# A fused decoder layer on eight cores: group 0's gate product in two halves, the load queue reordered, tokens scaled by TensorE, a shorter polynomial

### What does this kernel compute?

```python
h = x * rsqrt(mean(x * x) + EPS) * norm_w              # x is already layer-normed
proj = einsum('bsd,od->bso', h, in_proj_w)
gate, hBC, dt = proj[..., :8192], proj[..., 8192:18432], proj[..., 18432:]
hBC = silu(causal_conv(hBC, conv_w, conv_b))           # 4 taps
hid, B, C = ...                                        # 128 heads of 64; 8 groups, state 128
dt = softplus(dt + dt_bias);  A = -exp(A_log)
# scan over the sequence: decay exp(cumsum(A * dt)), states from B and hid * dt, read with C
y = (Y_diag + Y_off) + Dp * hid
yg = y * silu(gate)
y = groupnorm(yg) * gnorm_w                            # 8 groups of 1024 channels
out = residual + y @ out_proj_w.T
```

### What does the change do?

- The gate product of group 0 is cut: its blocks 0 and 1 stay in slot 1, blocks 2 and 3 are multiplied at the start of group 1, ahead of the turn of group 0's last duo.
- SyncE's queue: the step-size weights `wdt` go second (they were third on ScalarE's queue), gate blocks 2 and 3 go behind group 0's last hidden weights and group 1's B and C weights, and B and C of group 2 as well as parts of the gate, hidden and output loads are interleaved anew.
- VectorE only subtracts the mean (`xc`); ScalarE makes a diagonal matrix of the scales, and TensorE turns and scales by one product with it, where it had a transpose of scaled tokens.
- The polynomial has 4 terms with fitted coefficients, so 3 steps on VectorE in place of 5.
- 36 warm-up products in place of 50. `exp_a`, `neg_a`, the halving of the convolution table, the split of tile 1 and `quant_scales` stand later in their engines' programs.

```diff
--- before.py
+++ after.py
@@ -27,7 +27,7 @@
 GROUPS = 8
 LAST = GROUPS - 1
 WARM_UP = 44
-FIRST_WARM_UP = 50
+FIRST_WARM_UP = 36
 SECOND_WARM_UP = 12
 GCH = 1024
 PAIRS = GCH // P
@@ -50,6 +50,7 @@
 ROUND = float(2 ** 23)
 MID = 128.0
 MINUS = -1e30
+ATANH = (0.33333208142790355, 0.2001076362138231, 0.1400090260932672, 0.14005993539252168)
 
 F32 = mybir.dt.float32
 F32R = mybir.dt.float32r
@@ -135,7 +136,8 @@
         early = [top[0]]
         xt = put("xt", [P, 2, D_MODEL])
         ln = put("ln", [P, 2, D_MODEL])
-        hs = put("hs", [P, 2, D_MODEL])
+        xc = put("xc", [P, 2, D_MODEL])
+        rms_diag = put("rms_diag", [P, 2, P])
         wdt = put("wdt", [P, D_MODEL])
         dt_abs = put("dt_abs", [P, WIN])
         recip = put("recip", [P, WIN])
@@ -240,13 +242,13 @@
             "zero_osum", "ident", "ident_bf", "pair0", "pair1", "pair2", "upper", "causal0", "causal1",
             "scale0", "scale1", "rstd", "residual"))
         vec_pre = Steps(sem("vec_pre"), (
-            "stats0", "aggr0", "ms0", "stats1", "aggr1", "ms1", "var", "hs0", "hs1", "ln1",
+            "stats0", "aggr0", "ms0", "stats1", "aggr1", "ms1", "xc0", "xc1", "var", "ln1",
             "hf2", "hf3", "hlo0", "hlo1",
-            "ex2", "recip", "z", "p11", "p9", "p7", "p5", "p3", "log1p",
+            "ex2", "recip", "z", "p3", "p2", "p1", "log1p",
             "dt", "acs_old", "acs_own", "f0", "f1"))
         act_pre = Steps(sem("act_pre"), (
-            "warm", "exp_a", "neg_a", "hf0", "hf1", "hhi0", "hhi1", "conv_half", "abs", "ex", "dtx", "zsq", "p13",
-            "ac", "dt_twice", "fex", "acs_twice", "eacs_twice", "tab_f0", "tab_f1", "tab_f2", "tab_c0", "tab_c1", "tab_c2", "tab_c3", "tab_c4", "tab_c5"))
+            "warm", "diag0", "diag1", "hf0", "hf1", "hhi0", "hhi1", "abs", "ex", "conv_half", "dtx", "zsq", "p4",
+            "exp_a", "neg_a", "ac", "dt_twice", "fex", "acs_twice", "eacs_twice", "tab_f0", "tab_f1", "tab_f2", "tab_c0", "tab_c1", "tab_c2", "tab_c3", "tab_c4", "tab_c5"))
         pe_pre = Steps(sem("pe_pre"), ("turn_h0", "turn_h1", "dt", "rows", "tables"))
 
         w_hi_made = sem("w_hi_made")
@@ -359,8 +361,11 @@
 
             def load_wo(g):
 
-                first = 0 if g == 0 else 4 * g + QRAW - 4
-                for n in range(first, min(4 * (g + 1) + QRAW - 4, 4 * GROUPS)):
+                first = 4 * g + QRAW - 4
+                wo_blocks(first, min(first + 4, 4 * GROUPS))
+
+            def wo_blocks(first, end):
+                for n in range(first, end):
 
                     past(sp, out_made, n - QRAW + 1)
                     sp.dma_start(wo_raw[:, n % QRAW], w_out[n]).then_inc(wo_in[n % QRAW], 16)
@@ -373,39 +378,45 @@
                     sp.dma_start(rows[b * OWN:(b + 1) * OWN, g % 2], src).then_inc(rows_in[g % 2], 16)
 
             sp.dma_start(xt[:, 0], x_win[0:P]).then_inc(x_in[0], 16)
+            sp.dma_start(wdt[:], w_dt).then_inc(wdt_in, 16)
             sp.dma_start(bc_raw[:, 0, 0], w_bc[0, :, 0]).then_inc(bc_in[0], 16)
             load_hid(0, 0)
             sp.dma_start(bc_raw[:, 0, 1], w_bc[0, :, 1]).then_inc(first_c_in, 16)
             load_hid(0, 1)
             gate_blocks(0, KT // 2)
             load_hid(0, 2)
-            gate_blocks(KT // 2, KT)
             load_hid(0, 3)
             sp.dma_start(gn_all[:], gn_tab).then_inc(late_tabs_in, 16)
             for b in range(2):
                 sp.dma_start(d_all[b * OWN:(b + 1) * OWN], d_tab[b:b + 1].to_broadcast([OWN, GROUPS, HB])
                              ).then_inc(late_tabs_in, 16)
             load_bc(1)
+            gate_blocks(KT // 2, KT)
             load_hid(1, 0)
             load_hid(1, 1)
-            gate_blocks(KT, QRAW)
             load_hid(1, 2)
+            gate_blocks(KT, QRAW + 2)
             load_hid(1, 3)
-            load_gate(1)
-            load_wo(0)
+            load_bc(2)
+            wo_blocks(0, 2)
 
             sp.wait_ge(rows_out, 16)
             load_rows(1)
+            wo_blocks(2, QRAW)
+            load_hid(2, 0)
+            gate_blocks(QRAW + 2, QRAW + KT)
+            load_hid(2, 1)
             for g in range(1, GROUPS + 1):
                 if has(g) and g > 1:
                     load_gate(g)
-                if has(g + 1):
+                if has(g + 1) and g > 1:
                     load_hid(g + 1, 0)
                     load_hid(g + 1, 1)
                 if g > 1:
                     load_wo(g - 1)
                 if has(g + 1):
-                    load_bc(g + 1)
+                    if g > 1:
+                        load_bc(g + 1)
                     load_hid(g + 1, 2)
                     load_hid(g + 1, 3)
                     load_rows(g + 1)
@@ -532,7 +543,6 @@
         def _(act):
             act.dma_start(xt[:, 1], x_win[P:2 * P]).then_inc(x_in[1], 16)
             act.dma_start(small[:], small_tab).then_inc(small_in, 16)
-            act.dma_start(wdt[:], w_dt).then_inc(wdt_in, 16)
             act.dma_start(dead_row[:], dead_in).then_inc(dead_row_in, 16)
 
             act.wait_ge(*pool_pre.until("half"))
@@ -552,10 +562,12 @@
                     high_part(n)
 
 
+            act.wait_ge(*pool_pre.until("ident"))
+            for b in range(2):
+                act.wait_ge(*pool_pre.until(f"scale{b}"))
+                act_pre.did(nc.scalar.activation(rms_diag[:, b, :], ident[:], ACT.Copy, scale=rms[:, b:b + 1]),
+                            f"diag{b}")
             act.wait_ge(small_in, 16)
-            act_pre.did(nc.scalar.activation(exp_a[:], alog, ACT.Exp), "exp_a")
-            act.wait_ge(*act_pre.until("exp_a"))
-            act_pre.did(nc.scalar.activation(neg_a[:], exp_a[:], ACT.Copy, scale=-1.0), "neg_a")
             act.wait_ge(*pe_pre.until("turn_h0"))
             for k in range(2):
                 act_pre.did(nc.scalar.activation(h_f[:, k, :], ps_t[0][:, k * WIN:(k + 1) * WIN], ACT.Copy,
@@ -567,8 +579,6 @@
                     act.wait_ge(*vec_pre.until("hf3"))
                 act_pre.did(nc.scalar.activation(h_hi[:, 2 * j:2 * j + 2, :], h_f[:, 2 * j:2 * j + 2, :], ACT.Copy),
                             f"hhi{j}")
-            act_pre.did(nc.scalar.activation(conv_flat, conv_flat, ACT.Copy, scale=0.5), "conv_half")
-            high_part(1)
 
             def tap(g, i, k):
 
@@ -636,6 +646,8 @@
                 act_pre.did(nc.scalar.activation(dt_abs[:], ps_o[:, 0:WIN], ACT.Abs, bias=dtb), "abs")
                 act.wait_ge(*act_pre.until("abs"))
                 act_pre.did(nc.scalar.activation(ex, dt_abs[:], ACT.Exp, scale=-1.0), "ex")
+                high_part(1)
+                act_pre.did(nc.scalar.activation(conv_flat, conv_flat, ACT.Copy, scale=0.5), "conv_half")
                 high_part(2)
                 act_pre.did(nc.scalar.activation(dtx, ps_o[:, 0:WIN], ACT.Relu, bias=dtb), "dtx")
 
@@ -644,11 +656,15 @@
                 act.wait_ge(*vec_pre.until("z"))
                 act_pre.did(nc.scalar.activation(zsq, z, ACT.Square), "zsq")
                 act.wait_ge(*act_pre.until("zsq"))
-                act_pre.did(nc.scalar.activation(poly[:], zsq, ACT.Copy, scale=1.0 / 13), "p13")
+                act_pre.did(nc.scalar.activation(poly[:], zsq, ACT.Copy, scale=ATANH[3]), "p4")
+                act_pre.did(nc.scalar.activation(exp_a[:], alog, ACT.Exp), "exp_a")
+                act.wait_ge(*act_pre.until("exp_a"))
+                act_pre.did(nc.scalar.activation(neg_a[:], exp_a[:], ACT.Copy, scale=-1.0), "neg_a")
 
             def step_falls():
 
                 act.wait_ge(*vec_pre.until("dt"))
+                act.wait_ge(*act_pre.until("neg_a"))
                 act_pre.did(nc.scalar.activation(ac_h[:], dt_h[:], ACT.Copy, scale=neg_a[:, 0:1]), "ac")
                 act_pre.did(nc.scalar.activation(colsrc[:, 1], dt_h[:, HIST:WIN].unsqueeze(1).to_broadcast([P, 2, OWN]),
                                                  ACT.Copy), "dt_twice")
@@ -756,10 +772,12 @@
             keep_warm(ps_g, FIRST_WARM_UP)
             pe.wait_ge(*pool_pre.until("ident"))
             for b in range(2):
-                pe.wait_ge(*vec_pre.until(f"hs{b}"))
+                pe.wait_ge(*vec_pre.until(f"xc{b}"))
+                pe.wait_ge(*act_pre.until(f"diag{b}"))
                 for k in range(KT):
                     at = (k % 2) * WIN + b * P
-                    ins = nc.tensor.transpose(ps_t[k // 2][:, at:at + P], hs[:, b, k * P:(k + 1) * P], ident[:])
+                    ins = nc.tensor.matmul(ps_t[k // 2][:, at:at + P], xc[:, b, k * P:(k + 1) * P], rms_diag[:, b, :],
+                                           start=True, stop=True)
                     if b and k % 2:
                         pe_pre.did(ins, f"turn_h{k // 2}")
 
@@ -891,10 +909,10 @@
                                                start=True, stop=True)
                 ins.then_inc(ydiag_made, 1)
 
-            def project_gate(g):
+            def project_gate(g, parts=range(KT)):
 
                 past(pe, gate_made, g)
```

(26 more changed lines are left out.)

### Where does the old version spend its time?

One profiled execution on the slowest core, in us unless ns is written; L12 is line 12 of the kernel. 1 busy time (PEld: TensorE's weight loads), 2 busy tenths in 40 slices (PEclk: granted clock), 3 DMA queues, 4 the chain that ended last, 5 costly groups with the idle time before them and its releaser, 6 DMA issues.

```text
span 258.8 us, 5454 instructions; the slowest of 8 cores (253.7 to 258.8 us)
## 1 busy us (share of the span) xinstructions
PE 244.2 (94%) x1945; PEld 182.3 (70%) x1945; DVE 201.5 (78%) x517; ACT 135.6 (52%) x284; POOL 136.9 (53%) x139
## 2 busy tenths in 40 slices
PE   4895996999999999999999999999999999997994
PEld 4680996895769596859687868876896679553432
DVE  3879399789769977897879796989699769977372
ACT  2574378446644674477447764577347634531021
POOL 6458164847473838382856287437745574540100
PEclk9998899899999999999999999999999999999999
DMA  6999999995999499959999999579986280034000
GB/s 136 328 335 332 329 342 313 307 302 215 306 269 316 89 336 308 294 129 298 346 296 268 324 301 335 203 194 335 314 256 197 56 316 7 0 92 153 0 0 23
DMA packets 17932, 60.18 MB, mean 233 GB/s; under 512 B 2513, under 2 KB 2898, under 8 KB 17650
## 3 DMA queue, kind: packets, MB, share of 16 engines
q1 hardware_dynamic: 17248, 59.00, 72.5%
q10 hardware_dynamic: 658, 0.84, 1.4%
HBM read 59.66 MB, written 0.16 MB: 231 GB/s over the span
## 4 chain that ended last, share of the span: by engine, by line
PE 86%; DMA 7%; SPq 2%; DVE 2%; issue 1%; ACT 1%; DVEq 0%; ACTq 0%
PE ps_p L745 14%; PE ps_p L746 13%; PE ps_p L747 13%; PE ps_g L901 10%; PE ps_o L943 10%; DMA gate_raw<-in_w_gate 7%; PE ps_t L859 6%; PE ps_s L877 4%; PE ps_d L889 3%; PE ps_p L788 2%; PE ps_t L836 2%; PE ps_o L958 1%; PE ps_t L911 1%; SPq L358 1%; PE ps_g L943 1%; DVE cacc L1153 1%
## 5 line engine op out<-in xcount | busy, mean ns | idle before, releaser
L462 POOL TENSOR_TENSOR w_lo<-hid_raw,w_hi 128x512 fp32r<-128x512 f32 x64 | 81.2, 1290 | 79.2 <-ACT w_hi L548 79.2
L1153 DVE SCALAR_TENSOR_TENSOR cacc<-ps_p,small,cacc 128x255 f32<-128x255 f32 (+2 forms) x240 | 92.3, 453 | 30.5 <-ACT cacc L583 29.7
L745 PE MATMUL ps_p<-h_hi,w_hi 128*128 128x256 f32 x288 | 86.0, 299 | 0.0
L746 PE MATMUL ps_p<-h_hi,w_lo 128*128 128x256 f32 x288 | 82.2, 285 | 0.0
L747 PE MATMUL ps_p<-h_lo,w_hi 128*128 128x256 f32 x288 | 82.0, 285 | 0.0
L583 ACT ACTIVATE cacc<-ps_p,small 128x256 f32<-128x256 f32 x80 | 39.2, 541 | 44.1 <-PE ps_p L747 43.6
L745 PEld LDWEIGHTS ps_p<-h_hi,w_hi 128*128 128x128 f32 x288 | 55.9, 194 | 2.2 <-DVE hid L1177 1.6
L746 PEld LDWEIGHTS ps_p<-h_hi,w_lo 128*128 128x128 f32 x288 | 56.0, 194 | 0.0
L747 PEld LDWEIGHTS ps_p<-h_lo,w_hi 128*128 128x128 f32 x288 | 55.9, 194 | 0.0
L591 ACT ACTIVATE ps_p<-cacc 128x512 f32<-128x512 f32 (+1 forms) x40 | 22.8, 570 | 47.7 <-DVE cacc L1153 47.7
L548 ACT ACTIVATE w_hi<-hid_raw 128x512 fp32r<-128x512 f32 x64 | 36.7, 625 | 0.0
(11 more groups left out here) (197 smaller groups left out, 277.9 us busy)
## 6 DMA issues: line engine op xcount, KB each, us to landing
hid_raw<-in_w_hid SPq DMA_DIRECT2D x32, 512.0 KB, 10.8
gate_raw<-in_w_gate SPq DMA_DIRECT2D x32, 512.0 KB, 7.7
wo_raw<-in_w_out SPq DMA_DIRECT2D x32, 512.0 KB, 6.5
bc_raw<-in_w_bc SPq DMA_DIRECT2D x7, 512.0 KB, 10.6
rows<-acs_rows SPq DMA_DIRECT2D x14, 128.0 KB, 10.2
ctx_raw<-in_ctx SPq DMA_DIRECT2D x1, 1024.0 KB, 12.2
wup<-in_w_up SPq DMA_DIRECT2D x1, 1024.0 KB, 12.2
bc_raw<-in_w_bc SPq DMA_DIRECT2D x2, 256.0 KB, 8.4
```

The lines of the kernel that those rows point to most:

```text
L462: nc.gpsimd.tensor_tensor(w_lo[:, n % WRING, :], raw_of(n)[0], w_hi[:, n % WRING, :].bitcast(F32), ALU.subtract).then_inc(w_lo_made, 1)
L745: nc.tensor.matmul(dst, hi, h_hi[:, k, :], start=first, stop=False)
L746: nc.tensor.matmul(dst, lo, h_hi[:, k, :], start=False, stop=False)
L1153: nc.vector.scalar_tensor_tensor(out=dst, in0=seen, scalar=conv_all[:, g, c, TAPS - 1 - j:TAPS - j], in1=dst, op0=ALU.mult, op1=ALU.add).t ...
```

### How long did it take before?

| | |
|---|---|
| time, median of 3 runs | 258.48 us (256.8 to 258.86) |
| profiled execution: time / span of its slowest core | 260.51 us / 258.8 us |
| spans of the 8 cores | 253.7 to 258.8 us |
| mean granted TensorE clock, cores 0 and 2 | 0.987, 1.000 |
| core 0 busy: TensorE, VectorE, GpSimd, ScalarE | 94%, 78%, 53%, 52% |
| bytes moved | 60.18 MB, 233 GB/s over the span |

### What happened to the run time?

The edit saved 0.61% of the run time.

| | before | after |
|---|---|---|
| time, median of 20 runs | 258.57 us | 256.85 us |
| ratio after / before, 95% interval | | 0.9939 (0.9921 to 0.9958) |
| profiled execution: time | 260.51 us | 257.21 us |
| profiled execution: spans of the 8 cores | 253.7 to 258.8 us | 251.0 to 254.5 us |

So the change is worth 0.6%, or 1.7 us, where 4.8 us were forecast. Three runs gave the first median of before (258.48 us), twenty gave 258.57.

What follows compares the result with a forecast made beforehand. TensorE was taken to bound the kernel past 50 us, and a VectorE chain the head. Slowest core: 258.5 - 2.2 (clean-core gain) - about 2.6 (losses of disturbed cores only) = 253.7 us, range 251.0 to 257.0 us.

Steps and rivals of the forecast that it cites:

- The head is what can move; behind 50 us nothing changes.: Past 50 us TensorE is busy throughout and untouched; only the first 50 us, where it stands still, can move the end.
- Deferring half of the gate product fills the 1.9 us wait, but alone gives nothing, since TensorE then waits for the silu of an earlier slot.: Group 0's last duo: about 2.4 us of gate product fills the 1.9 us wait for VectorE; alone it gains nothing.
- Two polynomial steps of 0.41 us count.: VectorE in the head: two polynomial steps fewer, 0.41 us each, shorten the limiting chain by 0.8 us.
- VectorE's 13.44 of 14 busy us: Core 2, 28 to 42 us: VectorE is busy 13.44 of 14 us, so the head there is a VectorE chain.
- A clean core gains 2.2 us.: Core without gate-weight waits or lost clock: 0.8 + 0.8 us shorter chain and some 0.5 us of VectorE gaps, about 2.2 us.
- Earlier weights, earlier turning and 14 fewer warm-up products start the projections 0.8 us sooner.: Start of the head: earlier step-size weights, earlier turning and fewer warm-up products start the projections about 0.8 us sooner.
- The strongest way to the slow side is a clock that falls behind the scattered waits of group 0.: Group 0: silu waits and held-back gate loads lower the clock on more cores, 3 us or more, about 260 us; slower 0.05.
- The slowest core sheds another 2.6 us that only disturbed cores lose.: Slowest core's head: most of 2.7 us of gate-weight waits and part of 3.3 us of lost clock go, about 2.6 us.

### Why the forecast of 253.7 us missed 256.85 us

**The main cause of the outcome.** Two things are added up in the 0.6%. In group 0 the change works: the stretch from the first projection to the first product of the old states falls from 30.5 to 31.5 us on clean cores (no wait for gate weights, no fall of the clock) to 29.0 to 29.6 us, and the 209.7 us behind it are untouched. In the head, ahead of the first projection, it takes part of that back on the cores that set the end. The 36 warm-up products end at about 7.3 us. A core whose tokens land late then idles 1.0 us and more, and where the full clock hadn't come by then its turn ran at the low level, 3.7 us against 2.04 us: on the two slow cores the trace has its first clock record at full speed at 12.4 and 12.0 us, on a late core with a fast turn at 7.2 us. With 50 warm-up products and all else as changed the kernel took 255.6 us, 1.5% under the kernel before (ratio 0.9852, interval 0.982 to 0.9884), against 0.9939 (0.9921 to 0.9958) with 36, and no core's turn took more than 2.34 us. So of the 1.5% that the change could have gained, 0.9 points went into this one constant; the two ratios come from separate comparisons with the kernel before, and with their intervals about half is what can be said. The changed kernel shows the same by itself: in 17 of 19 timings its slowest core had 254.3 us or more, and the two without such a core took 254.98 and 255.22 us.

**Step by step.**

- *The head is what can move; behind 50 us nothing changes.* Right: from the first product of the old states to the end, every core of both kernels took 209.7 to 209.8 us.
- *Deferring half of the gate product fills the 1.9 us wait, but alone gives nothing, since TensorE then waits for the silu of an earlier slot.* Right, and now shown: with the split and the new queue alone the 1.9 us wait was gone and 1.7 to 2.0 us appeared in front of slot 3 on every core. The moved half, put at about 2.4 us, took 1.94 us.
- *Two polynomial steps of 0.41 us count.* Right in size: with five steps put back into the changed kernel that same wait in front of slot 3 was 1.37 us, with three 0.44 us. But they count only with the split. With the whole change except the split and its queue order, the time was level with before (ratio 1.0009, interval 0.9969 to 1.005) and the 1.9 us wait was unchanged, because it is the latency of one slot and not an accumulated backlog. I had read VectorE's 13.44 of 14 busy us as a chain that any saving shortens; the saving showed only after the split had moved the wait to a place where the polynomial lies ahead of it.
- *A clean core gains 2.2 us.* About right: the fastest core of a timing had 253.8 us in the median before (13 timings of another comparison) and 251.4 us after (19), 2.4 us less.
- *Earlier weights, earlier turning and 14 fewer warm-up products start the projections 0.8 us sooner.* This step failed. It holds on the cores with early tokens, which started at 13.0 to 13.7 us before and at 12.0 to 12.9 us after. It fails where it counts: the two late cores that set the end started at 15.14 and 15.03 us, and late cores of the kernel before at 13.9 to 15.6 us. The fewer warm-up products stood in the sum as a saving, and what they cost on a core that waits for its tokens at the low clock wasn't in it.
- *The strongest way to the slow side is a clock that falls behind the scattered waits of group 0.* With the split and the queue alone it did fall there on two cores (a granted clock of 0.50 for 3.4 us), but in the profiled execution of the whole change no core has a recorded fall in group 0. In all 24 timings of the kernel before, the slowest core had a mean granted clock of 0.996 or less, in 17 of 19 of the changed kernel 0.999 or more. What the two slowest cores lost in the profiled execution, they lost ahead of the first projection and ahead of their first clock record, a stretch for which the profile reads 1.00.
- *The slowest core sheds another 2.6 us that only disturbed cores lose.* This term was mis-sized, and it is the other half of the miss. The profiled execution of before took 260.51 us, 1.9 us more than the median of 258.57. Its slowest core (258.8 us, with 2.7 us of waiting for gate weights and a low clock twice) was not the usual one: over 13 executions the slowest core had 257.0 us in the median. Taking the losses of that core off the median time counted time that isn't there in most executions. What the slowest core did gain was 257.0 to 254.7 us in the medians, 2.3 us, no more than the fastest. Even with 50 warm-up products it gained 257.3 to 253.9 us, 3.4 us, where the fastest gained 2.25 us (254.1 to 251.85), so by estimate some 1.2 us were to be had from this term in place of 2.6.

**The rival explanation** for the slow turn was its form, a turn that the trace lists as 16 instructions in place of 8. With the transposes put back, and 36 warm-up products kept, the kernel took 257.47 us (ratio 0.995, interval 0.9922 to 0.9978), no better than the whole change. One late core ran the turn, the second warm-up and the step-size products all at half rate, and another lost the clock again for 6.8 us behind its turn. With 50 warm-up products and the new turn every turn took 2.0 to 2.3 us. The form is not the cause. What it is worth by itself isn't shown, since the transposes weren't run with 50 products.

**What stays open.** Idle time alone doesn't decide whether a late core falls behind: with 36 products idle times of 1.00 and 1.16 us came with slow turns, and 1.18 and 1.34 us on other cores with fast ones. The clock records settle a part of it. In the four traces with 36 products seven cores made the turn at half rate. All seven had no clock record at full speed yet when the warm-up ended and then idled for 0.71 to 1.51 us, and it came only at 11.5 to 15.9 us; no core that had it by the end of the warm-up was slow in the turn. But four others without it saw it come in the pause, within 0.6 us. Why it comes at 5.9 us on one core and at 9.3 us on another that was kept busy, no run shows. Time less the span of the slowest core is 1.7 us in the kernel before, 2.1 us in the median of the changed one and 1.7 us again with 50 warm-up products, so 0.4 us of the time lie outside what the spans show. What the wdt load in its new place is worth by itself wasn't tried.

### What carries over to other kernels?

Warm-up work must last until TensorE is at its full clock, or until the data are there, on the latest core and not on the usual one: the metric is the slowest core. Fourteen products that cost an early core at most 1.5 us (50 took up to 5.51 us, 36 up to 4.02) kept late cores from losing 1.7 us in the turn. A granted clock of 1.00 ahead of the first clock record says nothing; compare the durations of equal instructions. A wait can be the latency of a stage or a backlog; before pricing a saving, ask which, and where the wait goes if work is moved into it, since moving work and shortening the chain may each give nothing and together give all. And a term that only the profiled execution's slowest core shows must be weighed by how far that execution lies above the median before it is taken off the median.

### What did the runs show of the hardware?

- TensorE starts at the low level. On core 2 of the changed kernel the 36 bf16 products of 128 columns ahead of the turn took 4.02 us, about 0.11 us each; the 12 equal ones behind it, at full clock, took 0.83 us, 0.07 us each. The Trainium skill, "TensorE: Matmul & The Clock Gate", section "Part 1: The HAM clock gate (the "warmup" mystery)", says that "the default state is throttled, and activity releases the throttle"; the traces agree.
- With TensorE kept busy from 3.3 us on, the full clock came at 5.9 to 9.3 us, at another time on each core. Where a pause of 0.7 to 1.5 us fell ahead of it, it came as late as 11.5 to 15.9 us on seven cores of four traces. The mean granted clock of the views doesn't show this; the durations do: 333 ns against 192 ns for one weight load of the turn.
- A turn of the tokens by products with a diagonal matrix (fp32, tiles of 128x128) is listed as twice the instructions of one by transposes and takes twice the time: 16 in 2.04 us against 8 in 1.04 us.
